# Layer 1's first two tiles prepared during layer 0's last feed-forward batch, and the feed-forward products in another order

## The diff under test

TensorE's loop over the feed-forward batches gets a new order: `centred` and `variance` of the next batch move ahead of `hidden(b, 1)` and `hidden(b, 2)`, `ffn_out` is issued in two parts with `spread_rstd` between them, and `attn_out` for the batch after next stands at the end of the iteration. In layer 0's last batch, the query and key products of layer 1's tiles 0 and 1 and the value product of tile 0 stand between the hidden products, and ScalarE and VectorE get the squares, sums and rotation that go with them. For that, several buffers of layer 0's feed-forward move to other places, and its last output product goes to another PSUM bank (`ffn_room`). VectorE's steps of the quantisation of weights and tokens are dealt out between the hidden products, and the normalised batch (`h_norm`) is written ahead of the addition of the previous output.

```diff
-        pT = take(1024)
-        o_tok = take(2 * 512).rearrange("p (s v r d) -> p s v r d", s=2, v=WINS, r=PAIRS)
+        spare = take(2048)
+        pT = spare[:, 0:1024]
+        o_tok = spare[:, 1024:2048].rearrange("p (s v r d) -> p s v r d", s=2, v=WINS, r=PAIRS)
...
-        sq_cen = sq[:, 0:512]
-        d_cen = raw_base[:, 1024:2048].rearrange("p (s n) -> p s n", s=2)
-        hid = rope_base[:, 0:3 * 512].rearrange("p (j n) -> p j n", j=3)
-        h_norm = qk_base[:, 1024:2048].rearrange("p (s n) -> p s n", s=2)
+        sq_cen = (rope_base[:, 0:512], sq[:, 0:512])
+        d_cen = [a[:, 1024:2048].rearrange("p (s n) -> p s n", s=2) for a in (prob_base, raw_base)]
+        hid = [a[:, 0:3 * 512].rearrange("p (j n) -> p j n", j=3) for a in (spare, rope_base)]
+        h_norm = [q_turned[:, :, :, :].rearrange("p s r q -> p s (r q)"), qk_base[:, 1024:2048].rearrange("p (s n) -> p s n", s=2)]
...
+        def ffn_room(c):
+
+            return pB[:, 0, :] if c == BATCH - 1 else pA[:, 1, :]
...
-                    if c == 1:
+                    if c == 3:
                         quantize("weights", 0)
...
+                        if c == NT:
+                            transposed_weights()
...
+                    if i + 2 < NT and i >= (0 if l else -2):
+                        squares_and_copy(c + 2)
...
                     if 1 <= b <= BATCH:
                         gelu(c - 1, 0)
+                    if 1 <= b < BATCH:
+                        centred_copies(b)
                     if l == 1 and 3 <= b:
                         second_part(b - 3)
+                    if c == BATCH and l == 0:
+                        squares_and_copy(NT)
                     if 1 <= b <= BATCH:
                         gelu(c - 1, 1)
-                    if 1 <= b < BATCH:
-                        centred_copies(b)
+                    if c == BATCH and l == 0:
+                        squares_and_copy(NT + 1)
                     if c == 0:
                         input_factors()
+                    if 1 <= b <= BATCH:
+                        gelu(c - 1, 2)
                     if l == 1 and 3 <= b:
                         quantised_tokens(b - 3)
...
+            def weights_quantised(i):
+
+                if i == 0:
+                    dve.wait_ge(s("w1_loaded"), 11 * 16)
+                quant_step("weights", 0, wrow[:, :], i)
...
                     c = l * BATCH + b
+                    if 2 <= b < BATCH:
+                        add_attn(b)
                     if 1 <= b <= BATCH:
                         hidden_product(c - 1, 0)
                     if c == 1:
                         recurrence(0)
-                    if l == 1 and 3 <= b:
-                        first_rest(b - 3)
+                    if c == 2:
+                        weights_quantised(0)
+                    if c == 3:
+                        weights_quantised(3)
                     if l == 1 and 2 <= b < BATCH + 2:
                         statistics(b - 2)
+                    if c == BATCH and l == 0:
+                        sum_of_squares(NT)
+                        sine_products(NT)
+                    if 1 <= b <= BATCH:
+                        hidden_product(c - 1, 1)
+                    if 1 <= b < BATCH:
+                        plus_epsilon(b)
+                    if c == 1:
+                        recurrence(1)
+                    if c == 2:
+                        weights_quantised(1)
+                        weights_quantised(2)
+                    if c == 3:
+                        weights_quantised(4)
                     if l == 1 and 3 <= b:
                         quant_b("tokens", b - 3)
-                    if 2 <= b < BATCH:
-                        add_attn(b)
-                    if 1 <= b <= BATCH:
-                        hidden_product(c - 1, 1)
-                    if c == 1:
-                        recurrence(1)
-                    if l == 1 and 3 <= b:
-                        second_rest(b - 3)
                     if l == 1 and 2 <= b < BATCH + 2:
                         normalised(b - 2)
+                    if c == BATCH and l == 0:
+                        rotated(NT)
+                        sum_of_squares(NT + 1)
                     if 1 <= b <= BATCH:
                         hidden_product(c - 1, 2)
-                    if c == 1:
-                        recurrence(2)
-                        recurrence(3)
-                    if 1 <= b < BATCH:
-                        plus_epsilon(b)
+                    if c == 3:
+                        weights_quantised(5)
                     if l == 1 and 2 <= b < BATCH + 2:
                         a = b - 2
                         if a >= 2:
                             dve.wait_ge(s("xqT_ps"), a - 1)
                         quant_a("tokens", a, xn2[:, 4 * a:4 * a + 4, :].rearrange("p t d -> p (t d)"))
-                    if 1 <= b <= BATCH:
-                        dve.wait_ge(s("z_ps"), c)
-                        for p, v in halves:
-                            dve.scalar_tensor_tensor(xs[p, b - 1, v], pA[p, (c - 1) % 2, :], b2_sb[p, l:l + 1],
-                                                     xs[p, b - 1, v], ALU.add, ALU.add).then_inc(s("ffn_added"), 1)
                     if b < BATCH:
                         dve.wait_ge(s("rb_ps"), c + 1)
...
+                        dve.tensor_tensor(h_norm[l][:, c % 2, :], pB[:, 1, :], d_cen[l][:, c % 2, :], ALU.mult).then_inc(s("h_done"), 1)
+                    if 1 <= b <= BATCH:
+                        dve.wait_ge(s("z_ps"), c)
+                        for p, v in halves:
+                            dve.scalar_tensor_tensor(xs[p, b - 1, v], ffn_room(c - 1)[p], b2_sb[p, l:l + 1],
+                                                     xs[p, b - 1, v], ALU.add, ALU.add).then_inc(s("ffn_added"), 1)
+                    if l == 1 and 3 <= b:
+                        second_rest(b - 3)
+                    if l == 1 and 1 <= b <= BATCH:
+                        sum_block(b - 1)
+                    if l == 1 and 2 <= b < BATCH:
+                        first_rest(b - 2)
+                    if c == 1:
+                        recurrence(2)
+                        recurrence(3)
+                    if c == 2:
+                        scale_w1(1)
+                    if c == 3:
+                        rotary_tables(1)
+                        quant_b("weights", 0)
                     if c == 0:
                         scaled_inputs()
...
+            def local_values(g):
+
+                l, t = divmod(g, NT)
+                b, j = divmod(t, TPB)
+                if g >= 1:
+                    pe.wait_ge(s("v_copied"), g)
+                if g >= 3:
+                    pe.wait_ge(s("normed"), 2 * (g - 2))
+                pe.matmul(pE[:, 0, :], xs[:, b, j * P:(j + 1) * P], wqkv_sb[:, l, 1024:1536],
+                          start=True, stop=True).then_inc(s("v_ps"), 1)
+
+            def queries_and_keys(g):
+
+                l, t = divmod(g, NT)
+                b, j = divmod(t, TPB)
+                hT = xs[:, b, j * P:(j + 1) * P]
+                if l == 0:
+                    pe.wait_ge(s("xs_done"), 2 * (b + 1))
+                else:
+                    pe.wait_ge(s("ffn_added"), 2 * l * BATCH if g >= NT + 2 else 2 * (BATCH - 1))
+                    pe.wait_ge(s("wqkv1_loaded"), 16)
+                if g >= 1:
+                    pe.wait_ge(s("raw_done"), g)
+                pe.matmul(pA[:, 0, :], hT, wqkv_sb[:, l, 0:512], start=True, stop=True)
+                pe.matmul(pA[:, 1, :], hT, wqkv_sb[:, l, 512:1024], start=True, stop=True).then_inc(s("qk_ps"), 1)
...
-                    if b >= 2:
-                        pe.wait_ge(s("ffn_added"), 2 * (c - 1))
+                    if c >= 1:
+                        pe.wait_ge(s("attn_added"), 2 * c)
                     for k in range(4):
-                        mm = pe.matmul(pA[:, c % 2, :], wow[l][:, k, :], o_all[:, k, b * SEQ:(b + 1) * SEQ],
+                        mm = pe.matmul(pA[:, 0, :], wow[l][:, k, :], o_all[:, k, b * SEQ:(b + 1) * SEQ],
                                        start=(k == 0), stop=(k == 3))
...
+                def ffn_out(b, parts):
                     c = l * BATCH + b
-                    for j, (o, m) in enumerate(HID_TILES):
+                    if 0 in parts and c >= 1:
+                        pe.wait_ge(s("ffn_added"), 2 * c)
+                    for j in parts:
+                        m = HID_TILES[j][1]
                         pe.wait_ge(s("hid_done"), 3 * c + j + 1)
-                        mm = pe.matmul(pA[:, c % 2, :], w2w[l][0:m, j, :], hid[0:m, j, :], start=(j == 0), stop=(j == 2))
-                    mm.then_inc(s("z_ps"), 1)
+                        mm = pe.matmul(ffn_room(c), w2w[l][0:m, j, :], hid[l][0:m, j, :], start=(j == 0), stop=(j == 2))
+                    if 2 in parts:
+                        mm.then_inc(s("z_ps"), 1)
...
+                        if c == NT:
```

(94 more changed lines are left out.)

58 lines of the change are left out of this document (7 added, 51 removed).

## The program it belongs to

```python
def _layer(x, wqkv, qs, ksc, wo, lg, lb, w1, b1, w2, b2):
    h = shift_token(x)
    q, k, v = to_heads(h @ wqkv)                  # 8 heads of 64
    q = l2norm(q) * qs
    k = l2norm(k) * ksc
    q, k = rotary_xpos(q, k)
    x = x + local_attention(q, k, v) @ wo         # windows of 64, look back one
    h = shift_token(x)
    h = (h - mu) / jnp.sqrt(var + 1e-05) * lg + lb
    a, g = jnp.split(h @ w1 + b1, 2, axis=-1)
    return x + (a * jax.nn.gelu(g)) @ w2 + b2

def fp4_linear(x, w):
    return jnp.einsum('bsk,nk->bsn', fp4_quant_dequant(x), fp4_quant_dequant(w))

x = L0_attn_x                                     # (4, 512, 128)
xn = _layernorm(x)
x = x + _L0_attn_ref(xn, ...) + _L0_ffn_ref(xn, ...)   # _L0_ffn_ref: _layer twice
xn = _layernorm(x)
x = x + _L1_attn_ref(xn, ...) + _L1_ffn_ref(xn, ...)   # _L1_ffn_ref: fp4_linear three times
```

## Baseline

| | before |
|---|---|
| median of 3 runs | 681.4 us (679.59 to 682.56) |
| the profiled execution, its own time | 677.22 us |
| span of its trace | 675.5 us |
| TensorE busy | 583.3 us, 86% |
| VectorE busy | 537.1 us, 80% |
| ScalarE busy | 414.8 us, 61% |
| GpSimd busy | 385.6 us, 57% |
| layer 0's feed-forward on TensorE, last three batches | 189.6 to 229.3 us |
| layer 1's feed-forward on TensorE | 387.3 to 458.2 us |

### One profiled run, no edit

One profiled execution on the slowest core, in us unless ns is written; L12 is line 12 of the kernel. 1 busy time (PEld: TensorE's weight loads), 2 busy tenths in 40 slices (PEclk: granted clock), 3 DMA queues, 4 the chain that ended last, 5 costly groups with the idle time before them and its releaser, 6 DMA issues. The chain is left out here.

```text
span 675.5 us, 13676 instructions
## 1 busy us (share of the span) xinstructions
PE 583.3 (86%) x5289; PEld 340.3 (50%) x5289; DVE 537.1 (80%) x835; ACT 414.8 (61%) x710; POOL 385.6 (57%) x326
## 2 busy tenths in 40 slices
PE   3899999988999778999998799876986999999886
PEld 1456666665544435666665545443543455555432
DVE  6899999995664589999997337888789999976722
ACT  3689899886411348989997223244246566667673
POOL 5889999960140097999994232342115787762341
PEclk9899999999789979999999989899796999999999
DMA  5500000000010000000000000132330000000010
GB/s 177 134 11 1 2 1 2 1 2 2 6 41 1 0 0 1 2 2 2 2 2 2 0 1 0 48 90 55 91 96 2 1 2 4 3 2 2 3 49 16
DMA packets 17052, 14.61 MB, mean 22 GB/s; under 512 B 6066, under 2 KB 15068, under 8 KB 16988
## 3 DMA queue, kind: packets, MB, share of 16 engines
q1 hardware_dynamic: 16988, 13.73, 7.1%
HBM read 6.19 MB, written 1.05 MB: 11 GB/s over the span
## 5 line engine op out<-in xcount | busy, mean ns | idle before, releaser
L414 POOL TENSOR_TENSOR arena<-arena 128x512 f32<-128x512 f32 x64 | 109.6, 1734 | 31.9 <-issue 19.4
L425 POOL TENSOR_TENSOR rn<-ss,mhalf 128x16 f32<-128x16 f32 x32 | 102.0, 3188 | 2.7
L771 ACT ACTIVATE arena<-pB 128x512 f32<-128x512 f32 x156 | 75.5, 527 | 35.4 <-PE pB L1642 34.7
L496 POOL TENSOR_SCALAR_AFFINE_SELECT arena<-arena 128x256 f32<-128x256 f32 (+1 forms) x96 | 49.4, 540 | 71.5 <-ACT arena L771 60.4
L438 POOL TENSOR_TENSOR rst<-var,mhalf 128x4 f32<-128x4 f32 x8 | 9.0, 1124 | 96.2 <-DVE var L990 96.2
L1214 DVE TENSOR_REDUCE nm<-pA 128x2 f32<-128x1024 f32 (+1 forms) x64 | 50.7, 812 | 7.9 <-PE pA L1615 4.7
L602 ACT ACTIVATE arena<-pC,b1e_sb 128x512 f32<-128x512 f32 (+1 forms) x24 | 16.4, 683 | 58.1 <-PE pC L1412 58.1
L1483 PE MATMUL pB<-identf,arena 128*128 128x128 f32 x256 | 34.7, 279 | 18.9 <-DVE arena L1027 18.9
L1483 PEld LDWEIGHTS pB<-identf,arena 128*128 128x128 f32 x256 | 27.7, 140 | 44.3 <-DVE arena L1027 43.2
L1027 DVE TENSOR_TENSOR arena<-arena,rn 128x1024 f32<-128x1024 f32 x32 | 45.7, 1427 | 1.8 <-POOL rn L425 1.8
L1052 DVE TENSOR_TENSOR arena<-arena 128x512 f32<-128x512 f32 x64 | 45.9, 759 | 0.0
(11 more groups left out here) (240 smaller groups left out, 1492.8 us busy)
## 6 DMA issues: line engine op xcount, KB each, us to landing
arena<-arena SPq DMA_DIRECT2D x48, 128.0 KB, 2.4
arena<-wqkv SPq DMA_DIRECT2D x2, 768.0 KB, 4.1
x_tok<-x SPq DMA_DIRECT2D x4, 256.0 KB, 5.3
out<-lru_out SPq DMA_DIRECT2D x4, 256.0 KB, 2.5
arena<-w SPq DMA_DIRECT2D x2, 341.0 KB
rope_sb<-rope SPq DMA_DIRECT2D x1, 512.0 KB, 6.1
arena<-wo SPq DMA_DIRECT2D x2, 256.0 KB
arena<-w SPq DMA_DIRECT2D x4, 64.0 KB
```

The lines of the kernel that those rows point to most:

```text
L414: pool.tensor_tensor(ropeA[:, v].rearrange("p (h d) -> p h d", h=HEADS), raw[:, g % 2, v].rearrange("p (h d) -> p h d", h=HEADS), table[:, ...
L425: pool.tensor_tensor(rn[:, g % 2, :], ss[:, g % 2, :], mhalf[:, :], ALU.pow).then_inc(s("rn_done"), 1)
L496: pool.affine_select(v, v, [[0, v.shape[1]], [1, P]], ALU.is_ge, zero, base=0, channel_multiplier=-1).then_inc(s("e_masked"), 1)
L771: act.activation(slot[:, a, lo:hi], pB[:, a, 0:hi - lo], ACT.Exp).then_inc(s("e_done"), 1)
```

## Forecast, written ahead of the run

TensorE was taken to bound both feed-forward loops and a chain through all engines the start of layer 1. The terms 3.5 + 6 + 3 = 12.5 us came off 681.4, giving 669 us, range 662 to 676 us.

## On the chip

Run time went down by 3.4%.

The change made the kernel faster: 655.4 us (median of 4 runs, 654.8 to 658.2) against 680.5 us for the kernel before (4 runs). The medians differ by 25 us. The ratio of the runs is 0.9657, with a 95% interval of 0.9619 to 0.9695, which makes it 23 us, with 21 to 26 as the interval. The forecast was 669 us with a range of 662 to 676 us: the right side, but half the size.

The account below looks back on a forecast made before the run.

Parts of the forecast that it names:

- TensorE bounds both loops, the start of layer 1 is a chain through all engines: Both feed-forward loops: TensorE sets the pace, with short waits on VectorE; layer 1's start is bound by a chain through all engines.
- Layer 0's loop, 3.5 us: Layer 0's feed-forward: the moved attention output product covers the wait for two batches, the third partly; about 3.5 us off.
- The start of layer 1, 6 us: Last batch of layer 0 grows by 6 us, yet layer 1's transposes start near 239.5 instead of 245.1; 6 us off in all.
- the second tile: Start of layer 1: the second tile, already begun, may give one us more.
- Layer 1's loop, 3 us: Layer 1's feed-forward: two TensorE waits move to later places, but new short waits appear; 3 of 5.3 us come off.
- two waits (5.3 us): Layer 1's feed-forward: TensorE stands 2.71 us for an addition behind a token quantisation and 2.64 us for that quantisation itself.
- waits on the hidden banks: Layer 1's feed-forward: without the attention product between hidden pairs, single-buffered hidden banks lose time and new short waits appear.
- An addition that queues behind a token quantisation: Layer 1's feed-forward: TensorE stands 2.71 us for an addition that waits its turn behind a token quantisation.
- The way to a slower kernel: VectorE's early-tile steps hold layer 0's last batch up 12 us, no gain elsewhere, layer 1 hidden banks wait: about 686 us.

## Afterwards

### Why the prediction was right in direction and wrong in size

The prediction said 669 us, faster by 12.5 us, as the sum of three places. The kernel took 655.4 us, 25 us less than the 680.5 us of the kernel before. **The main cause is that TensorE's waits in the two feed-forward loops and at the start of layer 1 went away, and with them stretches at low clock: from layer 0's first hidden product to the end of layer 1's feed-forward the profiled executions took 284.3 and 262.7 us, and of the 21.6 us between them 12.2 are idle time of TensorE and 9.4 are the same products done in less time.** Undone one at a time, the parts cost: the early tiles 12.7 us (668.1 us without them), layer 1's loop order 9.3 us (664.7 us with the old one), each to some 3 us, and TensorE's order in layer 0's loop 2.0 us (657.3 us), which four executions can't tell from nothing. These add up to 24.0 us, but VectorE's new order in layer 0, 4.1 us in the traces, is not among them. So the parts overlap or are off by some microseconds.

**TensorE bounds both loops, the start of layer 1 is a chain through all engines.** Right. The traces show the same work and less waiting: 47.55 to 41.28 us in layer 0's first three batches, 23.67 to 17.66 us from the last batch to layer 1's first transposes, 70.86 to 62.45 us in layer 1's loop.

**Layer 0's loop, 3.5 us.** Right mechanism, too small: 6.3 us. The attention output product, put at the end of the iteration, did cover the wait for the normalised batch. Missed was that VectorE's order also changed. It now writes the normalised batch ahead of an addition of 1.5 us, and its block of six weight-quantisation steps no longer stands in one piece. With TensorE's order alone taken back, the three batches took 43.49 us and the wait was 0.78 instead of 1.46 us. So TensorE's order was worth 2.2 us and the rest 4.1, and which of VectorE's steps gave these stays open.

**The start of layer 1, 6 us.** As a forecast of the rows this was right: from its start, layer 0's last batch took 6.2 us more until its output was added (9.57 and 15.79 us), as the 6 us of the forecast said. From the addition to the first transposes it took 1.9 us instead of 14.1. The stretch shrank by 6.0 us and the pipeline behind it by 0.9. The forecast's own steps come to 5.6 us for the transposes and 1 for the second tile, 6.6 in all, where it wrote 6. As a price of the early tiles the term was too small. Without them the kernel took 668.1 us, and 668.0 us with VectorE's tables and weight quantisation moved from ahead of the last batch's hidden products to behind them. Set beside this last kernel, the early tiles took 7.15 us off the stretch and 3.0 us off layer 1's pipeline. The second part goes with the clock: over the first three tiles it was 0.81 without the early tiles and 1.00 with them. One of the four profiled executions that have the early tiles had 0.87 there and a pipeline of 144.0 us. So the high clock went with the early tiles in three cases of four and was never seen without them, but they don't ensure it.

**Layer 1's loop, 3 us.** In the traces this is the step that failed most: 8.4 us there, 9.3 us when the loop was put back in its old order. The prediction counted two waits (5.3 us), took 2.3 us off again for waits on the hidden banks, and put the clock at nothing. Idle time in fact fell by 5.0 us (7.5 to 2.5), bank waits of 1.6 us included, because shorter waits at the start of batches went too. A further 3.4 us came from the clock: the same products took 63.3 us before and 60.0 after. Three more executions of the new loop took 63.4 to 64.0 us, so some 7 us is nearer to its usual worth, and 2 of them are clock. The prediction allowed for the clock only in its range, where it should have been a term of the sum.

**"An addition that queues behind a token quantisation", 2.71 us.** Wrong cause. A VectorE step of 0.17 us on 128x4 elements was held for 2.96 us, until a GpSimd memset of 3.51 us had ended, and everything behind it was late. With only that memset put after the step, in the kernel before, the wait fell to 1.06 us and the batch from 22.35 to 19.05 us. In the kernel after the memset runs at 407.52 to 411.03 us and the step comes at 411.92, so that they miss each other. Nothing in the forecast counted on that. It was luck, and by that experiment it is worth up to 3.3 of the 8.4 us.

**The clock over the whole kernel.** The median granted clock of the executions was 0.951 and 0.953 in two series of the kernel before (17 and 13 of them) and 0.962 after (4). An estimate from these: 679 x 0.047 = 32 us short of full clock before, and 655 x 0.038 = 25 us after, so some 7 of the 25 us, or less, as TensorE is idle for part of that time. The profiled pair differs by only 19.1 us because the one of before (677.2 us) was 3.3 us faster than its median, and the one of after (658.2 us) 2.8 us slower than its own, with the lowest clock of the four (0.959).

**The way to a slower kernel** had VectorE hold up the last batch of layer 0 by 12 us. It did not come: the batch was held up by 6.2 us, and TensorE waited in it 0.40 us for the second early tile and 0.94 us for the last hidden product.

### What to carry to other kernels

Where TensorE sets the pace, a removed wait can be worth more than its length, because the products behind it may run faster too: where only a wait was shortened, by 1.65 us, its batch gave back 3.3. It need not be: waits of 0.78 us between batches of layer 0, put back, cost just their length. So give the clock a term of its own in the sum, with a range from nothing to the length of the wait. When a tiny instruction has a long duration in a row, look at what the neighbouring engine was doing before blaming the instructions around it in the stream. Orders on several engines are one design: TensorE's order of layer 1's loop put back alone gave 678.5 us, and all three engines' old order 664.7 us.

### What the runs showed of the hardware that was not expected

- A VectorE tensor-scalar of 128x4 elements took 2.96 us while GpSimd ran a memset, and 0.17 us otherwise. Two-input operations on VectorE of 0.68 and 1.40 us ran beside the same memset at their usual length.
- VectorE's two-input operations can suffer beside a GpSimd operation that reads, but not beside each. The two sine products of a tile took 3.36 us in the kernel before, beside two GpSimd products of 2.94 us on 128x512 elements, and 1.28 us where GpSimd only raised 128x16 elements to a power for most of that time (2.93 us).
- Waits of 2.12 and 2.71 us on TensorE were followed by products at about half speed (2.04 and, a little later, 1.92 us for a pair that takes 1.02), at once or a few products later, and not always. At the same place of the code a wait of 2.12 us was followed by pairs of 1.10, 1.59 and 1.92 us in the kernel before, and by pairs of 1.10, 1.02 and 1.02 us in the kernel after without its early tiles. The same code therefore ran at different lengths: the first batch of layer 1's new loop took 15.35, 16.81, 16.30 and 16.93 us in four profiled executions, at a clock of 0.90, 0.82, 0.85 and 0.82.
